# Grouped feed-forward stage: multiply the two weight matrices of a group first, in a software pipeline over the groups

## What was changed

The hidden layer is no longer computed. For each group the kernel forms `merged = W1^T W2^T` (128x128) and `offset = b1 W2^T + b2`, and the output is `xn @ merged + offset`. Only W2 is transposed (4 blocks), since W1 as loaded already has its 512 rows on the partitions. The loop over the groups is unrolled into one block: all 32 loads are issued at its start into buffers for all 8 groups, each group with a semaphore of its own; TensorE runs turn(n), merge(n-1), outputs(n-2); the PSUM banks, `w2t`, `merged` and `offset` have two buffers each. ScalarE copies the transposed W2, VectorE takes the merged matrix and adds the offsets.

```diff
@@ -2777,61 +2777,99 @@
 def grouped_ffn_stage(core):
 
     nc, dram, bank = core.nc, core.dram, core.bank
+    CH, TILES = INTER // P, GTOK // P
     with ExitStack() as ctx:
         def sb(name, shape, dt=F32):
             return ctx.enter_context(nc.sbuf_tensor("grp_" + name, shape, dt))
 
-        names = ("loaded", "turned", "w_ready", "hid_done", "h_ready", "out_done", "stored")
+        names = ("turned", "w_ready", "merged", "merged_ready", "out_done", "stored")
         sems, zero = ctx.enter_context(signals(nc, ["grp_" + n for n in names]))
         sem = dict(zip(names, sems))
-        w1, w2, w1t, w2t = (sb(n, [P, 4, P]) for n in ("w1", "w2", "w1t", "w2t"))
-        b1, b2, h = sb("b1", [P, 4]), sb("b2", [P, P]), sb("h", [P, 4, GTOK])
-        with nc.Fori(0, NG) as g:
-            with nc.Block() as block:
-                @block.sync
-                def _(sp):
-                    one = bass.ds(g, 1)
-                    sp.dma_start(w1[:, :, :], dram["L3_ffn_W1"][one, :, :].rearrange("a (c p) h -> p (a c) h", p=P)).then_inc(sem["loaded"], 16)
-                    sp.dma_start(w2[:, :, :], dram["L3_ffn_W2"][one, :, :].rearrange("a p (c o) -> p (a c) o", o=P)).then_inc(sem["loaded"], 16)
-                    sp.dma_start(b1[:, :], dram["L3_ffn_b1"][one, :].rearrange("a (c p) -> p (a c)", p=P)).then_inc(sem["loaded"], 16)
-                    sp.dma_start(b2[:, :], dram["L3_ffn_b2"][one, :].to_broadcast([P, P])).then_inc(sem["loaded"], 16)
-                    sp.wait_ge(sem["loaded"], 64)
-
-                @block.tensor
-                def _(pe):
-                    pe.wait_ge(sem["loaded"], 64)
-                    for i, w in enumerate((w1, w2)):
-                        for c in range(4):
-                            last = nc.tensor.transpose(bank[i][:, c * P:(c + 1) * P], w[:, c, :], core.ident[:, :])
-                        last.then_inc(sem["turned"], 1)
-                    pe.wait_ge(sem["w_ready"], 1)
-                    for c in range(4):
-                        nc.tensor.matmul(bank[2 + c][:, :], w1t[:, c, :], core.xnt[:, bass.ds(g * GTOK, GTOK)], start=True,
-                                         stop=True).then_inc(sem["hid_done"], 1)
-                    pe.wait_ge(sem["w_ready"], 2)
-                    pe.wait_ge(sem["h_ready"], 4)
-                    for j in range(4):
-                        for c in range(4):
-                            last = nc.tensor.matmul(bank[6][:, j * P:(j + 1) * P], h[:, c, j * P:(j + 1) * P], w2t[:, c, :],
-                                                    start=(c == 0), stop=(c == 3))
+        loaded, zero_loaded = ctx.enter_context(signals(nc, [f"grp_loaded{g}" for g in range(NG)]))
+        w1, w2 = sb("w1", [P, NG, CH, P]), sb("w2", [P, NG, CH, P])
+        b1, b2 = sb("b1", [P, NG, CH]), sb("b2", [P, NG, P])
+        w2t, merged = sb("w2t", [P, 2, CH, P]), sb("merged", [P, 2, P])
+        offset = sb("offset", [P, 2, P])
+        turn_bank, merge_bank, out_bank = (bank[0], bank[1]), (bank[2], bank[3]), (bank[4], bank[5])
+        with nc.Block() as block:
+            @block.sync
+            def _(sp):
+                for g in range(NG):
+                    sp.dma_start(w2[:, g, :, :], dram["L3_ffn_W2"][g, :, :].rearrange("p (c o) -> p c o", o=P)).then_inc(loaded[g], 16)
+                    sp.dma_start(w1[:, g, :, :], dram["L3_ffn_W1"][g, :, :].rearrange("(c p) h -> p c h", p=P)).then_inc(loaded[g], 16)
+                    sp.dma_start(b1[:, g, :], dram["L3_ffn_b1"][g, :].rearrange("(c p) -> p c", p=P)).then_inc(loaded[g], 16)
+                    sp.dma_start(b2[:, g, :], dram["L3_ffn_b2"][g:g + 1, :].to_broadcast([P, P])).then_inc(loaded[g], 16)
+
+            @block.tensor
+            def _(pe):
+                def turn(g):
+                    pe.wait_ge(loaded[g], 64)
+                    if g >= 2:
+                        pe.wait_ge(sem["w_ready"], g - 1)
+                    for c in range(CH):
+                        last = nc.tensor.transpose(turn_bank[g % 2][:, c * P:(c + 1) * P], w2[:, g, c, :], core.ident[:, :])
+                    last.then_inc(sem["turned"], 1)
+
+                def merge(g):
+                    pe.wait_ge(sem["w_ready"], g + 1)
+                    if g >= 2:
+                        pe.wait_ge(sem["merged_ready"], 2 * (g - 1))
+                    for c in range(CH):
+                        nc.tensor.matmul(merge_bank[g % 2][:, 0:P], w1[:, g, c, :], w2t[:, g % 2, c, :], start=(c == 0), stop=(c == CH - 1),
+                                         skip_group_check=True)
+                    for c in range(CH):
+                        last = nc.tensor.matmul(merge_bank[g % 2][:, P:2 * P], b1[:, g, c:c + 1].to_broadcast([P, P]), w2t[:, g % 2, c, :],
+                                                start=(c == 0), stop=(c == CH - 1), skip_group_check=True)
+                    last.then_inc(sem["merged"], 1)
+
+                def outputs(g):
+                    pe.wait_ge(sem["merged_ready"], 2 * (g + 1))
+                    if g >= 2:
+                        pe.wait_ge(sem["stored"], g - 1)
+                    for t in range(TILES):
+                        at = g * GTOK + t * P
+                        last = nc.tensor.matmul(out_bank[g % 2][:, t * P:(t + 1) * P], core.xnt[:, at:at + P], merged[:, g % 2, :], start=True, stop=True)
                     last.then_inc(sem["out_done"], 1)
 
-                @block.scalar
-                def _(act):
-                    for c in range(4):
-                        act.wait_ge(sem["hid_done"], c + 1)
-                        nc.scalar.activation(h[:, c, :], bank[2 + c][:, :], ACT.Identity, bias=b1[:, c:c + 1]).then_inc(sem["h_ready"], 1)
-
-                @block.vector
-                def _(dve):
-                    for i, wt in enumerate((w1t, w2t)):
-                        dve.wait_ge(sem["turned"], i + 1)
-                        nc.vector.tensor_copy(wt[:, :, :], bank[i][:, :].rearrange("p (c q) -> p c q", c=4)).then_inc(sem["w_ready"], 1)
-                    dve.wait_ge(sem["out_done"], 1)
-                    nc.vector.tensor_tensor(core.y[:, bass.ds(g * 4, 4), :], bank[6][:, :].rearrange("p (j c) -> p j c", j=4),
-                                            b2[:, :].rearrange("p (a c) -> p a c", a=1).to_broadcast([P, 4, P]),
-                                            ALU.add).then_inc(sem["stored"], 1)
-            zero()
+                for n in range(NG + 2):
+                    if n < NG:
+                        turn(n)
+                    if 0 <= n - 1 < NG:
+                        merge(n - 1)
+                    if 0 <= n - 2 < NG:
+                        outputs(n - 2)
+
+            @block.scalar
+            def _(act):
+                for g in range(NG):
+                    act.wait_ge(sem["turned"], g + 1)
+                    if g >= 2:
+                        act.wait_ge(sem["merged"], g - 1)
+                    nc.scalar.copy(w2t[:, g % 2, :, :], turn_bank[g % 2].rearrange("p (c q) -> p c q", c=CH)).then_inc(sem["w_ready"], 1)
+
+            @block.vector
+            def _(dve):
+                def keep_merged(g):
+                    dve.wait_ge(sem["merged"], g + 1)
+                    if g >= 2:
+                        dve.wait_ge(sem["out_done"], g - 1)
+                        dve.wait_ge(sem["stored"], g - 1)
+                    nc.vector.tensor_copy(merged[:, g % 2, :], merge_bank[g % 2][:, 0:P]).then_inc(sem["merged_ready"], 1)
+                    nc.vector.tensor_tensor(offset[:, g % 2, :], merge_bank[g % 2][:, P:2 * P], b2[:, g, :], ALU.add).then_inc(sem["merged_ready"], 1)
+
+                def store(g):
+                    dve.wait_ge(sem["out_done"], g + 1)
+                    dve.wait_ge(sem["merged_ready"], 2 * (g + 1))
+                    nc.vector.tensor_tensor(core.y[:, g * TILES:(g + 1) * TILES, :], out_bank[g % 2].rearrange("p (t c) -> p t c", t=TILES),
+                                            offset[:, g % 2:g % 2 + 1, :].to_broadcast([P, TILES, P]), ALU.add).then_inc(sem["stored"], 1)
+
+                for n in range(NG + 2):
+                    if 0 <= n - 1 < NG:
+                        keep_merged(n - 1)
+                    if 0 <= n - 2 < NG:
+                        store(n - 2)
+        zero()
+        zero_loaded()
 
 
 def program(nc, dram, out, stop=None):
```

## What the kernel has to compute

```python
def _L3_ffn_ref(x, W1, b1, W2, b2):          # here x has 16 x 256 tokens: 8 groups of 512
    m = token_num // NUM_GEMMS
    xg = x.reshape(NUM_GEMMS, m, HIDDEN)     # NUM_GEMMS = 8, HIDDEN = 128
    h1 = jnp.einsum('gmh,goh->gmo', xg, W1) + b1[:, None, :]   # W1 (8, 512, 128)
    h2 = jnp.einsum('gmo,gho->gmh', h1, W2) + b2[:, None, :]   # W2 (8, 128, 512)
    return h2.reshape(orig_shape)

g = _silu(_L3_ffn_ref(xn, L3_ffn_W1, L3_ffn_b1, L3_ffn_W2, L3_ffn_b2))
x = x + s * g
```

## Where the time went without the edit

| | before |
|---|---|
| median of 3 runs | 5967.91 us (5953.04 to 5971.7) |
| profiled execution, own time | 6002.48 us |
| its span, first to last instruction | 6000.7 us |
| mean granted TensorE clock | 0.901 |
| PE busy / DVE busy / ACT busy, of the span | 83% / 64% / 48% |
| the grouped stage, first load issued to last store ended | 5828.82 to 5976.51 us of the span |

### Profiler output for the unedited kernel

The page is one execution under the profiler, slowest core; times in us unless marked ns, Lnnn a source line. Parts: engine busy times, 40 slices in busy tenths (PEclk is TensorE's granted clock), DMA queues, the critical chain, the costliest instruction groups (busy, mean ns, idle before and its releaser), DMA issues. The chain is left out here.

```text
span 6000.7 us, 144359 instructions
## 1 busy us (share of the span) xinstructions
PE 4953.3 (83%) x57229; PEld 3437.5 (57%) x57263; DVE 3836.2 (64%) x9149; ACT 2872.2 (48%) x6252; POOL 2568.8 (43%) x3065
## 2 busy tenths in 40 slices
PE   7699999999999999999999997626499992458875
PEld 3366666666666666666666665425366661336653
DVE  7677767777677777777767774764377776443321
ACT  2366555656556565565656564201166663212221
POOL 4576666666666666666766663002200000000000
PEclk9899999999999999999999999757799996766667
DMA  0211111111111111111111010021100000000001
GB/s 19 68 29 25 31 32 27 24 32 30 27 26 32 30 26 24 33 33 27 23 32 27 19 23 19 6 63 41 36 1 1 2 1 3 19 19 20 20 16 38
DMA packets 312161, 150.56 MB, mean 25 GB/s; under 512 B 146143, under 2 KB 301003, under 8 KB 311243
## 3 DMA queue, kind: packets, MB, share of 16 engines
q1 hardware_dynamic: 309451, 137.20, 9.4%
q0 software_dynamic: 2048, 4.20, 0.3%
HBM read 101.10 MB, written 27.41 MB: 21 GB/s over the span
## 5 line engine op out<-in xcount | busy, mean ns | idle before, releaser
L1426 POOL TENSOR_TENSOR loc_a<-loc_a,loc_b 128x512 f32<-128x512 f32 x768 | 976.6, 1274 | 240.2 <-DVE loc_b L1502 239.1
L1123 PE MATMUL psum<-loc_wqk,loc_xt 128*128 128x512 f32 x1536 | 827.7, 621 | 18.2 <-issue 6.5
L1186 PE MATMUL psum<-loc_m,xn_rows 128*128 128x128 f32 x6144 | 830.4, 278 | 5.0 <-DVE y_rows L1534 2.7
L1302 ACT ACTIVATE loc_sq<-psum 128x512 f32<-128x512 f32 x768 | 455.1, 593 | 696.5 <-PE psum L1123 696.0
L1451 POOL TENSOR_TENSOR loc_a<-loc_a,loc_rn 128x512 f32<-128x512 f32 x768 | 785.2, 1045 | 0.1
L1186 PEld LDWEIGHTS psum<-loc_m,xn_rows 128*128 128x128 f32 x6144 | 751.9, 193 | 40.8 <-issue 38.1
L1498 DVE TENSOR_TENSOR loc_a<-psum,loc_rope 128x512 f32<-128x512 f32 x768 | 524.1, 682 | 336.9 <-ACT loc_sq L1302 315.6
L1458 POOL TENSOR_TENSOR xn_cols<-xn_cols,loc_rec 128x512 f32<-128x512 f32 x384 | 394.1, 1047 | 752.9 <-DVE loc_rec L1529 752.6
L1502 DVE TENSOR_TENSOR loc_b<-psum,loc_rope 128x512 f32<-128x512 f32 x768 | 521.8, 679 | 0.0
L1339 ACT COPY xn_rows<-psum 128x512 f32<-128x512 f32 x768 | 411.6, 588 | 226.1 <-PE psum L1174 222.3
L1506 DVE TENSOR_REDUCE loc_n<-loc_sq 128x8 f32<-128x512 f32 x768 | 518.0, 674 | 0.0
(11 more groups left out here) (365 smaller groups left out, 9120.1 us busy)
## 6 DMA issues: line engine op xcount, KB each, us to landing
loc_x<-loc_shifted SPq DMA_DIRECT2D x192, 256.0 KB, 4.0
loc_shifted<-y_rows SPq DMA_DIRECT2D x144, 64.0 KB
loc_wqk<-in_L_ffn_Wqkv SPq DMA_DIRECT2D x24, 256.0 KB, 3.7
x_rows<-y_rows SPq DMA_DIRECT2D x96, 64.0 KB
x_rows<-y_rows SPq DMA_DIRECT2D x96, 63.5 KB
moe_w<-in_L_ffn_W SPq DMA_DIRECT2D x16, 256.0 KB, 4.8
l3a_qk<-l3a_rot SPq DMA_DIRECT2D x16, 256.0 KB, 2.1
grp_w<-in_L_ffn_W SPq DMA_DIRECT2D x16, 256.0 KB, 2.9
```

Of the source, the lines that this page charges most:

```text
L1123: nc.tensor.matmul(ring("p", i, unit), xt[:, b % 2, t * P:(t + 1) * P], wqk[:, unit * 512:(unit + 1) * 512], start=True, stop=True).then_i ...
L1186: last = nc.tensor.matmul(y_bank[:, 0:P], u[:, i % 2, h // 2, h % 2, :], m[:, h, :], start=(h == 0), stop=(h == HEADS - 1))
L1302: nc.scalar.activation(sq[:, g % 2, :], ring("p", i, unit), ACT.Square).then_inc(sem["squared"], 1)
L1426: nc.gpsimd.tensor_tensor(part, part, b_[:, g % 2, :], ALU.add).then_inc(sem["added"], 1)
```

## On the chip

Faster: a run takes 1.7% less time than it did.

The changed kernel takes 5857.78 us (median, 5848.01 to 5868.46), the kernel before 5964.12 us (5953.04 to 5971.7) beside it. The ratio is 0.9825, 95% interval 0.9809 to 0.9841: 106 us less as a difference of medians, 95 to 114 us by the interval.

The account below looks back on a forecast made before the run. The prediction took TensorE to set the changed stage's pace: 4.7 us first landing, 31 TensorE, 3 slow first group, 3 last copies and store, 2 clears, about 44 us; saving 104 us gives 5864 us, range 5843 to 5886.

Parts of the forecast that it names:

- All of the stage lies on the path that sets the end: Grouped stage: its whole 147.7 us sets the kernel's end, since the combine stage follows behind a barrier.
- The load wait of 4.7 us goes from all groups but the first: Start of each group's turn: the 4.7 us load wait disappears except before the first group.
- TensorE sets the pace, not the stream: Grouped stage: TensorE needs about 3.8 us a group, 31 us in all, more than the stream of loads.
- The four transposes: TensorE, each group: 4 of 8 transposes remain, taking half of 1.97 us.
- The products: TensorE, each group: 12 products of 128 columns, 24 instructions at the pace of 32 in 3.81 us, 2.9 us.
- The stream of loads: Loads of the grouped stage: 4.73 MB stream in 17.3 us, or 19.6 us at the final store's rate.
- 3 us for a slow first group: Start of the grouped stage: about 3 us extra because the first group runs slowly.
- 3 us for the last copies and store: End of the grouped stage: 3 us for the last copies and store, 0.69 us each.
- 2 us for semaphore clears: Grouped stage: 2 us for added semaphore clears.
- the bad side: TensorE in the grouped stage: clock stays low, 31 us become 46 us, kernel near 5880 us.
- The feared way to slower: Loads asked for together move ten times more slowly, some 180 us, kernel near 6005 us; chance of slower 0.01.

Follow-up runs that it names:

- run 8: Not a run label: in "The products run 8 in 0.89 us", "run" is a verb; 8 product instructions take 0.89 us from start to start.

## Review

### Why the prediction was right, and where its terms were off

**The main cause.** The grouped stage fell from 147.7 us to 36.5 us, which is 111.2 us, and the kernel's time by 106 us (95 to 114). Two causes add up, the removal of the waits of a serial turn and the merging of the matrices, and neither does it alone. Stages were measured in these combinations; in all but the 147.7 the loop over the groups is also written out:

| grouped stage, us | products as before | matrices merged |
|---|---|---|
| groups one after another, loads in each turn | 147.7 | 111.6 |
| groups one after another, all loads up front | 98.4 | not measured |
| pipeline, one group's loads at a time | not measured | 54.7 |
| pipeline, all loads up front | 74.9 | 36.5 |

The pipeline with early loads is worth 72.8 us without merging and 75.1 us with it; merging is worth 38.4 us in the pipeline and 36.1 us in serial turns, where some 3 us of it are shorter gaps between the turns, more likely from writing the loop out. So about two thirds of the gain come from removing the waits of a serial turn and a third from merging, which in the pipeline cut TensorE's busy time from 66.0 to 27.8 us. Part of the first is the clock and not the wait. With all loads up front and the products as before, the second turn of the loop shortened from 17.8 to 11.2 us. In it the 8 transposes took 1.06 us instead of 1.97 and the 512-column products 3.70 us instead of 4.42. On the path this counts from start to start: from the transposes to the products 1.41 us instead of 1.99, and from there to the output products 4.57 instead of 5.29, together 1.3 of the 6.6 us.

The profiled execution of the kernel before, 6002.48 us, was longer than any timed one. For the changed kernel and the four variants of the table the stage shortened by 2 to 9 us more than the kernel did, so the 147.7 us may be a little more than usual. There is no second trace of this kernel that could show it.

**All of the stage lies on the path that sets the end.** Right. The next stage starts with ScalarE's load of the table for SiLU, and in each run it began 1.4 to 1.9 us after the grouped stage's last store ended.

**The load wait of 4.7 us goes from all groups but the first.** Right for the steady state: TensorE waited for loads twice in the stage. Wrong for the first group: from the first issue to the first transpose it took 7.24 us, not 4.7. In the changed kernel with only one group's loads asked for at a time the same instruction followed after 5.03 us. The 4.7 us came from a turn in which nothing else was in flight; the term was taken over without asking what the loads behind would do to it.

**TensorE sets the pace, not the stream.** Right, and the step that mattered most: leaving out the products of b1, 8 of the 28 instructions of a group, cut the period of a group from 3.12 to 2.23 us and the stage to 29.8 us. The size was too large: 3.8 us a group were forecast. The four transposes were put down at half of 1.97 us, 1.0 us, a time read at a granted clock of 0.50; at 1.00 the next instruction starts 0.44 us after them. The products run 8 in 0.89 us from start to start, 2.7 for 24, where 2.9 were put down. The stream of loads was put at 17 to 20 us and was longer: the last load was issued 21 us after the first, and nearly all of the 4.7 MB had moved 24 us after it. That still left it shorter than TensorE's 28.5 us.

**3 us for a slow first group.** Right in kind: TensorE's granted clock was 0.50, the lower level of 1.2 GHz, for the first 6 us after the landing (5792.43 to 5798.38 us), and 1.00, which is 2.4 GHz, from 5798.38 us to its last instruction. From the first transpose to the last output TensorE took 28.5 us, of which eight steady periods would be 25.0, so the slow start cost about 3.5, of which 0.7 was a wait for the second group's loads and the rest the clock. Forecast for both together: 34.

**3 us for the last copies and store, 2 us for semaphore clears.** Both too large. From TensorE's last product to the end of the last store it was 0.7 us, as the pipeline had the other copies done, and the gaps at the two ends of the stage grew by 0.2 us in all.

Summed up: 4.7 + 31 + 3 + 3 + 2 = 44 us were forecast for the stage and its edges, 36.7 us measured. One term was too small by 2.5 us, the others too large by 10. The mechanism held and the total erred by 7 us of 111, within the spread of the whole kernel, whose executions differ by 20 us. That the saving forecast, 104 us, lies closer to the 106 us of the kernel than to the 111.2 us of the stage is luck, as is the part of the errors that cancelled. The low clock that was named as the bad side, 0.67 as in the stretch ahead of the stage, didn't come: from the first transpose to the last product the mean granted clock was 0.90, and 1.00 from 5798.38 us on. The price of that bad side, 46 us, was also too high for its own clock: it stretched the whole 31 us by 0.67, though the transposes, 8 of the 31 us, had been read at 0.50 already.

**The feared way to slower,** transfers asked for together that move ten times more slowly, isn't there: the last of the 32 loads was issued 21 us after the first (5806.24 against 5785.19 us), and with the products of b1 left out all eight groups were loaded, computed and stored in 29.8 us.

Short bursts of work between load waits went with a low clock: the mean granted was 0.77 in the loop before, 0.57 with merging alone, which shortens the bursts and keeps the waits, and 0.98 in the turns whose data were in place. The Trainium skill, "TensorE: Matmul & The Clock Gate", section "HAM oscillation — how this bites in real kernels", says that a loop whose matmuls are separated by DMA waits is throttled again and again; these numbers agree.

Within the pipeline, asking for all loads up front instead of one group at a time was worth 18.2 us of stage (54.7 against 36.5). The Trainium skill, "DMA: Bandwidth & Descriptors", section "Rules for kernel authors", advises to issue a DMA early and to wait on its semaphore late; these runs agree.

### What to carry to other kernels

Price a pipelined stage by the engine with the most work a group, at the pace that its instructions have when it doesn't idle: prices read in a loop that waits hold a slower clock, and make the new stage look longer than it will be (here 8 transposes took 1.97 us in the loop and 1.06 us once their data were in place). Merging the two linear layers paid nearly the same with the waits and without them, 36 and 38 us, as TensorE was on the path in both; measure each part alone before the credit is given to one. The first load of a stream didn't land as soon as a load alone: its data were in use after 7.2 us against 5.0.

### What the runs showed that was not expected

Loads asked for together land later, the first of them too. From the first issue to the first transpose it took 7.2 us in the changed kernel, 7.4 in the pipeline without merging, 6.9 with the products of b1 left out, and 5.9 with all loads up front and the groups one after another. With one group's loads in flight it took 4.6 to 5.3 us in every turn but three; in those three one issue took 1.5 to 1.8 us, and the transposes followed after 5.8 to 6.3. The landing times after, and with one group's loads at a time, from the DMA views of the two stages (KB each, median us from issue to landing):

```profile
grp_w<-in_L_ffn_W SPq DMA_DIRECT2D x16, 256.0 KB, 4.2
...
grp_b<-in_L_ffn_b SPq DMA_DIRECT2D x8, 64.0 KB, 5.0
```

```profile
grp_w<-in_L_ffn_W SPq DMA_DIRECT2D x16, 256.0 KB, 3.1
grp_b<-in_L_ffn_b SPq DMA_DIRECT2D x8, 64.0 KB, 3.3
```

Issues were held up more often in the changed kernel: most took 0.4 to 0.5 us, seven took 0.8 us or more, and the one of this row, from its timeline, five times as long as most. The three long issues above show that it also happens with few loads in flight. Its cause stays open.

```profile
5797.42 2.50 SPq L2801 DMA_DIRECT2D grp_b<-in_L_ffn_b  x1
```

The clock moved from group to group where TensorE idled briefly. With one group's loads at a time it waited for loads before six of the seven later groups, 0.5 to 4.9 us, and the same 8 instructions took 1.06 us in some groups and 1.92 us in others. In the group after a wait of 2.12 us the granted clock was 0.66 on average, in the start of the one after a wait of 1.82 us it was 1.00. Such waits were paid for twice: against the changed kernel TensorE waited 10.9 us more for loads (21.7 against 10.8) and was busy 7.2 us more (35.0 against 27.8) with the same instructions, which together are the 18.2 us by which the stage was longer.
